# A first pass that turns five of its blocks by 32x32 squares instead of two more by matmul transposes

**Profiler page.** The page is one execution under the profiler, slowest core; times in us unless marked ns, Lnnn a source line. Parts: engine busy times, 40 slices in busy tenths (PEclk is TensorE's granted clock), DMA queues, the critical chain, the costliest instruction groups (busy, mean ns, idle before and its releaser), DMA issues.

```text
span 366.8 us, 4464 instructions
## 1 busy us (share of the span) xinstructions
PE 359.8 (98%) x1596; PEld 294.9 (80%) x1596; DVE 329.8 (90%) x318; ACT 276.7 (75%) x247; POOL 63.4 (17%) x134
## 2 busy tenths in 40 slices
PE   8899999999999999999999999999999999999995
PEld 6787788878888888888888888888888888888884
DVE  4898899899889987999989988999898998999994
ACT  5886778788687777897887776886967868688741
POOL 0000000000000005927000170703408062000000
PEclk9999999999999999999999999999999999999998
DMA  7999999999999999999999999999999999999910
GB/s 255 415 411 407 425 416 411 422 422 421 419 422 420 424 419 416 375 384 394 385 422 398 416 392 402 395 394 420 382 416 396 399 412 378 425 423 422 412 47 29
DMA packets 27445, 141.60 MB, mean 386 GB/s; under 512 B 4896, under 2 KB 7584, under 8 KB 12576
## 3 DMA queue, kind: packets, MB, share of 16 engines
q1 hardware_dynamic: 23184, 139.16, 94.0%
q0 software_dynamic: 4096, 2.11, 2.2%
q10 hardware_dynamic: 144, 0.07, 0.1%
HBM read 137.12 MB, written 2.10 MB: 380 GB/s over the span
## 4 chain that ended last, share of the span: by engine, by line
PE 90%; DMA 6%; SPq 1%; DVE 1%; ACT 1%; issue 0%; ACTq 0%
PE ps_acc L758 30%; PE ps_acc L769 30%; PE ps_acc L761 29%; DMA raw<-in_a_wide 6%; SPq L286 1%; PE ps_turn L712 1%; PE ps_acc L719 1%; ACT a_hi L315 1%; DVE a_lo L460 0%; DVE stat L566 0%; SPq L254 0%; DVE mean_var L613 0%; DVE sums L561 0%; ACT rows L382 0%; DVE centred L633 0%
## 5 line engine op out<-in xcount | busy, mean ns | idle before, releaser
L460 DVE TENSOR_TENSOR a_lo<-raw,a_hi 128x2048 fp32r<-128x2048 f32 (+2 forms) x168 | 292.7, 1778 | 27.3 <-ACT a_hi L315 25.6
L315 ACT ACTIVATE a_hi<-raw 128x2048 fp32r<-128x2048 f32 (+2 forms) x168 | 248.8, 1507 | 57.0 <-DMA raw<-in_a_wide 27.9
L758 PE MATMUL ps_acc<-a_hi,x_hi 128*128 128x512 f32 x256 | 101.3, 396 | 1.7 <-ACT a_hi L315 1.6
L761 PE MATMUL ps_acc<-a_hi,x_lo 128*128 128x512 f32 x256 | 100.0, 391 | 0.0
L758 PE MATMUL ps_acc<-a_hi,y_hi 128*128 128x512 f32 x252 | 98.3, 390 | 0.0
L761 PE MATMUL ps_acc<-a_hi,y_lo 128*128 128x512 f32 x252 | 98.1, 389 | 0.0
L769 PE MATMUL ps_acc<-a_lo,x_hi 128*128 128x512 f32 x256 | 70.2, 391 | 0.0
L769 PE MATMUL ps_acc<-a_lo,y_hi 128*128 128x512 f32 x252 | 67.5, 390 | 0.0
L758 PEld LDWEIGHTS ps_acc<-a_hi,x_hi 128*128 128x128 f32 x256 | 48.2, 188 | 14.8 <-ACT a_hi L315 3.3
L769 PEld LDWEIGHTS ps_acc<-a_lo,x_hi 128*128 128x128 f32 x256 | 47.8, 188 | 10.8 <-DVE a_lo L460 1.0
L761 PEld LDWEIGHTS ps_acc<-a_hi,x_lo 128*128 128x128 f32 x256 | 48.2, 188 | 9.8 <-DVE x_lo L452 0.3
(11 more groups left out here) (51 smaller groups left out, 74.1 us busy)
## 6 DMA issues: line engine op xcount, KB each, us to landing
raw<-in_a_rows SPq DMA_DIRECT2D x64, 1024.0 KB, 9.2
raw<-in_a_wide SPq DMA_DIRECT2D x36, 1024.0 KB, 12.3
raw<-in_a_cols SPq DMA_DIRECT2D x16, 1024.0 KB, 10.1
raw<-in_a_wide SPq DMA_DIRECT2D x22, 512.0 KB, 12.4
out<-rows SPq DMA_DIRECT2D x7, 256.0 KB, 9.2
landed<-sums POOLq DMA_DIRECT2D x80, 16.0 KB, 6.1
raw<-in_a_wide SPq DMA_DIRECT2D x4, 256.0 KB, 3.6
x_raw<-in_x SPq DMA_DIRECT2D x2, 512.0 KB, 12.8
```

Source lines behind the costliest of these rows:

```text
L315: nc.scalar.activation(a_hi[:, u % SPLIT, span(u, h)], raw[:, u % RAW, span(u, h)], ACT.Copy)\
L460: nc.vector.tensor_tensor(a_lo[:, u % SPLIT, span(u, h)], raw[:, u % RAW, span(u, h)], a_hi[:, u % SPLIT, span(u, h)].bitcast(F32), ALU.su ...
L758: nc.tensor.matmul(acc, side_hi[:, tile], part, start=k == 0, stop=False)
L761: mm = nc.tensor.matmul(acc, side_lo[:, tile], part, start=False, stop=False)
```

**Old kernel.**

| | before |
|---|---|
| median time | 369.41 us |
| profiled execution, its own time | 368.91 us |
| profiled execution, span | 366.8 us |
| PE busy | 359.8 us (98%) |
| DVE busy | 329.8 us (90%) |
| ACT busy | 276.7 us (75%) |
| POOL busy | 63.4 us (17%) |
| share of the DMA engines, 135 to 300 us | 1.01 to 1.04 |
| granted TensorE clock | 0.996 |
| chain that ended last | PE 90%, DMA 6% |
| TensorE transposes L712, from 140 to 200 us | x20, 271 ns each |
| ScalarE copies of a first-pass block L323 | x5, 598 ns each |
| GpSimd's copy issues L439 for blocks 3 to 5 | x48, 500 ns each |

**Computes.**

```python
def _L0_gnn_ref(x, evals, evecs, t):
    t_eff = jnp.clip(t[0], 1e-08, None)
    x_spec = jnp.einsum('nk,nc->kc', evecs, x)
    coefs = jnp.exp(-evals * t_eff)[:, None]
    out = jnp.einsum('nk,kc->nc', evecs, coefs * x_spec)
    return out
...
x = _layernorm(x + _L0_gnn_ref(x, L0_gnn_evals, adj, L0_gnn_t), axis=-1)
```

**Modification.** Blocks 1 to 5 of the first pass, instead of 3 to 5, go through VectorE's squares and GpSimd's copies. A block's squares are made at every third unit from unit 50 on (before, every second), and its scaling is placed eight units behind them. The moved blocks land in four places in turn, two of `landed` and two of `rows`, and the squares take turns in three blocks of `x_raw`. The second pass takes the spectral blocks of each result block in the order 0, 1, 2, 6, 3, 7, 4, 5, and the host lays the matrix rows out in that order.

```diff
--- before.py
+++ after.py
@@ -31,7 +31,8 @@
 WARM = 8
 HALF = W // 2
 MOVED = 5
-EARLY = range(3, 6)
+EARLY = range(1, 6)
+K_ORDER = [0, 1, 2, 6, 3, 7, 4, 5]
 Q = 32
 BACK = 10
 EPS = 1e-5
@@ -101,7 +102,7 @@
         x_turned_loaded = sem("x_turned_loaded")
         added = sem("added")
         spectra_ready = sem("spectra_ready")
-        spectra_landed = [sem(f"spectra_landed{i}") for i in range(2)]
+        spectra_landed = [sem(f"spectra_landed{i}") for i in range(T)]
         moved_hi_ready = sem("moved_hi_ready")
         moved_lo_ready = sem("moved_lo_ready")
         squares_ready = sem("squares_ready")
@@ -216,19 +217,29 @@
 
         def early_squares(b):
 
-            return x_raw[:, (MOVED + b - EARLY.start) * W:(MOVED + b - EARLY.start + 1) * W]
-
-        def early_landed(b, m):
-
-            return landed[:, b % 2].rearrange("p (q m c) -> p m q c", m=T, c=Q)[:, m]
+            at = MOVED + (b - EARLY.start) % (BLOCKS - MOVED)
+            return x_raw[:, at * W:(at + 1) * W]
+
+        def early_landed(b):
+
+            i = (b - EARLY.start) % T
+            return landed[:, i] if i < 2 else rows[:, i - 2].rearrange("p m c -> p (m c)")
+
+        def early_tile(b, m):
+
+            return early_landed(b).rearrange("p (q m c) -> p m q c", m=T, c=Q)[:, m]
+
+        def spectra_copies(b):
+
+            return 16 * T * T * ((b - EARLY.start) // T + 1)
 
         def squares_due(u):
 
-            return [b for b in EARLY if HEAD + 2 + 2 * (b - EARLY.start) == u]
+            return [b for b in EARLY if HEAD + 2 + 3 * (b - EARLY.start) == u]
 
         def early_due(u):
 
-            return [b for b in EARLY if HEAD + 10 + 4 * (b - EARLY.start) == u]
+            return [b for b in EARLY if HEAD + 10 + 3 * (b - EARLY.start) == u]
 
         def due(u, lag):
 
@@ -334,11 +345,11 @@
 
             def round_moved_y(b):
 
-                act.wait_ge(spectra_landed[b % 2], 16 * T * T * ((b - EARLY.start) // 2 + 1))
+                act.wait_ge(spectra_landed[(b - EARLY.start) % T], spectra_copies(b))
                 for m in range(T):
                     k = b * T + m
                     y = nc.scalar.activation(y_hi[:, k * C:(k + 1) * C].rearrange("p (q c) -> p q c", c=Q),
-                                             early_landed(b, m), ACT.Copy, scale=coef[:, k:k + 1])
+                                             early_tile(b, m), ACT.Copy, scale=coef[:, k:k + 1])
                 y.then_inc(moved_hi_ready, 1)
 
             def norm_moved(g):
@@ -432,12 +443,13 @@
             def move_spectra(b):
 
                 pool.wait_ge(spectra_ready, b - EARLY.start + 1)
-                if b >= EARLY.start + 2:
-                    pool.wait_ge(moved_lo_ready, b - EARLY.start - 1)
+                if b >= EARLY.start + T:
+                    pool.wait_ge(moved_lo_ready, b - EARLY.start - T + 1)
                 for a in range(T):
                     for q in range(T):
-                        nc.gpsimd.dma_start(landed[a * Q:(a + 1) * Q, b % 2, q * C:(q + 1) * C],
-                                            early_squares(b)[q * Q:(q + 1) * Q, a * C:(a + 1) * C]).then_inc(spectra_landed[b % 2], 16)
+                        nc.gpsimd.dma_start(early_landed(b)[a * Q:(a + 1) * Q, q * C:(q + 1) * C],
+                                            early_squares(b)[q * Q:(q + 1) * Q, a * C:(a + 1) * C])\
+                            .then_inc(spectra_landed[(b - EARLY.start) % T], 16)
 
             for b in EARLY:
                 move_spectra(b)
@@ -476,6 +488,9 @@
 
                 dve.wait_ge(lo_used, HEAD)
                 dve.wait_ge(x_lo_ready, len(X_ENDS) - 1)
+                if b >= EARLY.start + BLOCKS - MOVED:
+                    sent = b - BLOCKS + MOVED
+                    dve.wait_ge(spectra_landed[(sent - EARLY.start) % T], spectra_copies(sent))
                 nc.vector.transpose(early_squares(b), ps_acc[:, b]).then_inc(spectra_ready, 1)
 
             def low_moved_y(b):
@@ -485,7 +500,7 @@
                     k = b * T + m
                     tile = slice(k * C, (k + 1) * C)
                     y = nc.vector.scalar_tensor_tensor(out=y_lo[:, tile].rearrange("p (q c) -> p q c", c=Q),
-                                                       in0=early_landed(b, m), scalar=coef[:, k:k + 1],
+                                                       in0=early_tile(b, m), scalar=coef[:, k:k + 1],
                                                        in1=y_hi[:, tile].bitcast(F32).rearrange("p (q c) -> p q c", c=Q),
                                                        op0=ALU.mult, op1=ALU.subtract)
                 y.then_inc(moved_lo_ready, 1)
@@ -714,7 +729,7 @@
 
             def half_products(acc, side, part, i, h, start, stop):
 
-                u, k = UNITS - 1, TILES - T + i
+                u, k = UNITS - 1, K_ORDER[-1] * T + i
                 at = i * W + h * HALF
                 return nc.tensor.matmul(acc, side[:, k * C:(k + 1) * C], part[:, u % SPLIT, at:at + HALF],
                                         start=start, stop=stop, skip_group_check=h == 0)
@@ -753,9 +768,9 @@
             def hi_products(u, h):
                 pe.wait_ge(hi_ready, made(u, h))
                 for i in range(span(u, h).start // W, span(u, h).stop // W):
-                    acc, k, side_hi, side_lo = operands(u, i)
+                    acc, k, at, side_hi, side_lo = operands(u, i)
                     tile, part = slice(k * C, (k + 1) * C), a_hi[:, u % SPLIT, i * W:(i + 1) * W]
-                    nc.tensor.matmul(acc, side_hi[:, tile], part, start=k == 0, stop=False)
+                    nc.tensor.matmul(acc, side_hi[:, tile], part, start=at == 0, stop=False)
                     if u < HEAD and i == 0:
                         pe.wait_ge(x_lo_ready, x_piece(head(u, T - 1)[0]) + 1)
                     mm = nc.tensor.matmul(acc, side_lo[:, tile], part, start=False, stop=False)
@@ -765,9 +780,9 @@
             def lo_products(u, h):
                 pe.wait_ge(lo_ready, made(u, h))
                 for i in range(span(u, h).start // W, span(u, h).stop // W):
-                    acc, k, side_hi, _ = operands(u, i)
+                    acc, k, at, side_hi, _ = operands(u, i)
                     mm = nc.tensor.matmul(acc, side_hi[:, k * C:(k + 1) * C], a_lo[:, u % SPLIT, i * W:(i + 1) * W],
-                                          start=False, stop=k == TILES - 1 or u == UNITS - 2 and i == T - 1)
+                                          start=False, stop=at == TILES - 1 or u == UNITS - 2 and i == T - 1)
                 if h == steps(u) - 1:
                     mm.then_inc(lo_used, 1)
 
@@ -775,9 +790,10 @@
 
                 if u < HEAD:
                     k, b = head(u, i)
-                    return ps_acc[:, b], k, x_hi, x_lo
-                acc, k = ps_acc[:, bank(u // PER_BLOCK)], u % PER_BLOCK * T + i
-                return (acc, k, x_hi, x_lo) if u < PHASE else (acc, k, y_hi, y_lo)
+                    return ps_acc[:, b], k, k, x_hi, x_lo
+                acc, q = ps_acc[:, bank(u // PER_BLOCK)], u % PER_BLOCK
+                at = q * T + i
+                return (acc, at, at, x_hi, x_lo) if u < PHASE else (acc, K_ORDER[q] * T + i, at, y_hi, y_lo)
 
             def unit(u):
                 b, q = u // PER_BLOCK, u % PER_BLOCK
@@ -791,10 +807,10 @@
                     pe.wait_ge(sums_ready, turns(b - 2) if b >= BLOCKS else 1)
                 if u < HEAD:
                     pe.wait_ge(x_hi_ready, x_piece(head(u, T - 1)[0]) + 1)
-                if b == BLOCKS and q in EARLY:
-                    pe.wait_ge(moved_lo_ready, q - EARLY.start + 1)
+                if b == BLOCKS and K_ORDER[q] in EARLY:
+                    pe.wait_ge(moved_lo_ready, K_ORDER[q] - EARLY.start + 1)
                 elif b == BLOCKS:
-                    pe.wait_ge(y_lo_ready, turns(q))
+                    pe.wait_ge(y_lo_ready, turns(K_ORDER[q]))
                 hi_products(u, 0)
                 for h in range(1, steps(u)):
                     hi_products(u, h)
@@ -839,7 +855,7 @@
         "x_turned": np.ascontiguousarray(x.T),
         "a_wide": np.concatenate(wide),
         "a_cols": np.ascontiguousarray(tiles(adj)[HEAD:]),
-        "a_rows": tiles(adj.T[order_k][:, order]),
+        "a_rows": tiles(adj.T[order_k.reshape(BLOCKS, W)[K_ORDER].ravel()][:, order]),
         "evals": np.ascontiguousarray(evals[order_k].reshape(N // P, P).T),
         "t": np.ascontiguousarray(inputs["L0_gnn_t"]),
     }
```

**Estimate beforehand.** The prediction took TensorE's stream of matmuls to bound the kernel. Removing the turns of two blocks, 2 x 0.48 = 0.96 us, from 369.41 us, with the added work beside the path, gave 368.5 us, between 368.1 and 369.3 us.

**After the run.** The kernel now needs 0.54% more time.

The changed kernel takes 371.86 us (6 runs, 371.58 to 372.22), the kernel before 369.51 us (6 runs, 369.25 to 370.92) in the same comparison: ratio 1.0054, 95% interval 1.0037 to 1.0072. It is slower by about 2.3 us; the forecast was 0.9 us faster.

The account below looks back on a forecast made before the run.

Parts of the forecast that it names:

- the removed turns: TensorE's four transposes each for blocks 1 and 2, 0.48 us a block; removing both should return 0.96 us.
- The small copies slow the loads, of which some are waiting ahead: GpSimd's 32 more copies slow the matrix loads; some loads wait ahead, and no time was charged.
- TensorE's stream bounds the kernel, so what is taken out of it shortens the run: From 135 us to the end TensorE waits once, 0.4 us; removed instructions save their length if no new wait opens.
- VectorE's lead carries the added work; unit 67 is tightest, and unit 70 behind it: Units 48 to 70: about 10 us spare against about 12.4 us of work; a lead of about 3 us just carries the rest.
- GpSimd's copies fit into the eight units given to each block: GpSimd's 32 more copy issues, 0.5 us each, fit into each block's eight units.
- The way to the other side: VectorE loses its lead around units 64 to 70, or copies delay matrix loads: 2 us of waits, about 370.4 us; slower 0.09.

**Why the prediction was wrong.**

**The main cause.** The 32 added copies of 16 KB slow the matrix loads, and the end of the kernel hangs on a load. With 32 such copies added to the kernel before, used by nothing, it took 372.52 us where it takes 369.75 us. The changed kernel with blocks 4 and 5 scaled without waiting for their copies took 371.85 us; with those 32 copies also left out it took 370.14 us. The loads of the changed kernel landed 3.16 us late at unit 71 and 3.23 us late at unit 113, and the last units of TensorE were 3.21 us late in the profiled execution. Two steps of the forecast failed: it put the copies' cost at nothing, and it took the removed turns for a gain of the run.

**"The small copies slow the loads, of which some are waiting ahead."** This is the larger failure. The mechanism is right, and its cost was put at nothing. A price stood in the trace before: a unit of loads takes 2.48 us undisturbed and about 3 us under GpSimd's copies, 1.8 us for each block of 16 copies, so 3.6 us for two blocks more. The landings of units 52 to 71 were in fact 2.7 us longer, and the 32 copies cost the run 1.7 us (taken out of the changed kernel) to 2.8 us (added to the kernel before). The loads waiting ahead did not absorb that: in the second pass a load comes every 2.8 us and TensorE uses one in 2.72 us, so a delay of the loads is not made up again.

**"TensorE's stream bounds the kernel, so what is taken out of it shortens the run."** This step failed too. The removed turns gave TensorE their 0.97 us, as forecast from 0.48 us each; they were visible from 160 us on. But the forecast took a waits view with a single wait of 0.4 us to mean that the loads had room, and at one place they had none. In the kernel before, the landings from unit 72 to 116 take (321.64 - 198.51) / 44 = 2.80 us each. Where a result block ends, ScalarE and VectorE have 16.4 us of work without a pause between the landing of unit 113 and the remainder matmuls of unit 116, in every trace. VectorE was itself at its limit there: in the kernel before it had not stood for a load since 239 us, and took 21.81 us for eight units, TensorE 21.76 us. TensorE before already lost 0.2 us at units 115 to 117, spread so that no wait is shown. So TensorE could be given 0.97 us, and with the loads no earlier had to give it back at unit 116 at the latest. With the copies of two blocks left out of the changed kernel, so two turns fewer and the loads of unit 71 as before, the time was 370.14 us beside 369.75 us, and TensorE fell in that trace from 0.41 us early at unit 115 to 0.50 us late at unit 116.

**"VectorE's lead carries the added work; unit 67 is tightest, and unit 70 behind it."** Nearly right for unit 67: TensorE lost 0.39 us at units 67 and 68. But the lateness of VectorE has a second effect that the forecast left out: it frees raw buffers later. With no copies at all, the time was 369.65 us beside 370.04 us and no gain was seen; in that trace VectorE was 0.89 us later than before at the first square turn of the second pass, with loads held by full buffers, and unit 113 landed 0.65 us late. That this delay ate the gain is read from that one trace and was not isolated by a run.

**"GpSimd's copies fit into the eight units given to each block."** Wrong for the last block. The issues fit, at 0.5 us each, but the copies landed at a slower pace, one in 0.67 to 0.74 us, so the queue grew; the last copies of block 5 landed about 14 us after their issue, and TensorE lost 1.83 us at units 70 and 71. This did not set the end: with the wait for the copies of blocks 4 and 5 removed, and the copies still running, the kernel took 371.85 us.

**The way to the other side** was named as VectorE losing its lead, or copies that delay the matrix loads, with 2 us of waits and 370.4 us. It held the right mechanism at half its size: TensorE's losses were 4.1 us against the 0.97 us gained.

**Open.** Whether a faster TensorE is held first by the loads or by VectorE's own work was not separated: no run made VectorE's work less or the loads faster alone. What sets the 2.80 us of a landing between units 72 and 116, DMA engines that are full or the loop through six buffers, was not separated; the share of the DMA engines there is 1.02 in the kernel before. An estimate points to the DMA engines: eight loads at 2.48 us, the 16 copies of a result block at 1.5 to 1.8 us and its store of 256 KB at the loads' pace (0.6 us) make 22.0 to 22.3 us, and the loads of units 97, 105 and 113 landed 22.1 us apart. Why 0.26 MB of copies costs the loads 1.5 to 1.8 us, when it fills the engines for 1.0 us, is open too. The medians of the kernel before lay between 369.51 and 370.04 us in the three comparisons, so effects of a few tenths are not resolved.

**What to carry to other kernels.**

When two streams run at nearly the same pace, follow the slower one from landing to use, and look for the place where the engines in between never pause: there the landing, and the work behind it, set the time, however few waits are shown. The smallest time from landing to use is not that place by itself. In the kernel before it was 7.3 us, at unit 112, where nothing was lost; at unit 116, where TensorE was held, it was 8.3 us. Price a small copy by what it does to the big loads beside it, at the pace that the same trace shows with and without copies. The longest new wait in the trace need not be the cause: keep the traffic and remove the wait, then keep the arithmetic and remove the traffic.

**What was not expected of the hardware.**

Sixteen copies of 16 KB within the chip's own memory, 0.26 MB in rows of 512 bytes, delayed the loads by 1.5 to 1.8 us, in which time the undisturbed stream (1.05 MB in 2.48 us) moves 0.6 to 0.8 MB. In the changed kernel, copies issued by GpSimd every 0.5 us landed one in 0.67 to 0.74 us while the matrix loads ran, so that the time from the last issue to the last landing grew from about 7 us for the first block to about 14 us for the fifth.
